# Scores of the fifth row block: 384 and 256 columns from column 128 on, in place of 512 and 128

### What is the reference?

```python
q = rmsnorm(q, q_rms_w); k = rmsnorm(k, k_rms_w)
bias = -dist[None, :, :] * ALIBI_SLOPES[:, None, None]
scores = jnp.einsum('bthd,bshd->bhts', q, k) * scale + bias[None]
scores = jnp.where(causal[None, None], scores, -jnp.inf)
attn = jax.nn.softmax(scores, axis=-1)
y = jnp.einsum('bhts,bshd->bhtd', attn, v)
```

### What does the change do?

The fifth row block (t = 4, 640 columns) is placed at columns 128 to 768 of the two banks in place of 0 to 640. The bank boundary then divides it into 384 and 256 columns. VectorE reads it from column 128 on. All other row blocks are as before, and the number of matmuls is the same.

```diff
+    def score_parts(t):
+        cuts = [0, 3, 5] if t == HB else [0, min(4, t + 1), t + 1]
+        return [(c, k) for c, k in zip(cuts, cuts[1:]) if k > c]
+
+    def score_at(t):
+        return P if t == HB else 0
...
-                dve.tensor_tensor_reduce(out=srow[:, P * ROW_AT[t]:P * ROW_AT[t] + k], in0=scores[:, 0:k], in1=alibi[:, par, T - k:T],
+                dve.tensor_tensor_reduce(out=srow[:, P * ROW_AT[t]:P * ROW_AT[t] + k], in0=scores[:, score_at(t):score_at(t) + k], in1=alibi[:, par, T - k:T],
...
-                for c0 in range(0, t + 1, 4):
-                    k = slice(c0 * P, min(t + 1, c0 + 4) * P)
+                for first, end in score_parts(t):
+                    k = slice(first * P, end * P)
+                    out_ = scores[:, score_at(t) + first * P:score_at(t) + end * P]
                     for n, (a, b) in enumerate(((qT_hi, kT_hi), (qT_hi, kT_lo), (qT_lo, kT_hi))):
-                        last = pe.matmul(scores[:, k], a[:, par, q], b[:, par, k], start=n == 0, stop=n == 2)
+                        last = pe.matmul(out_, a[:, par, q], b[:, par, k], start=n == 0, stop=n == 2)
```

### What does the profiler show before the change?

How to read it: one execution, slowest core, us unless ns; L and a number is a source line. 1 busy time by engine, 2 the same in 40 slices (tenths; PEclk the granted TensorE clock), 3 DMA queues, 4 the chain that set the end, 5 groups by cost and what they waited for, 6 DMA issues and landing times.

```text
span 709.0 us, 13641 instructions
## 1 busy us (share of the span) xinstructions
PE 666.1 (94%) x4468; PEld 621.2 (88%) x4468; DVE 518.8 (73%) x1218; ACT 461.9 (65%) x1024; POOL 311.3 (44%) x192
## 2 busy tenths in 40 slices
PE   3889987999999999999999999999999999679997
PEld 2678876989999999999999999999999997568886
DVE  6856663568787967878696787868778788876654
ACT  6444734678786777877677776867778675454442
POOL 3286525346353543535344354534445430204662
PEclk9999997999999999999999999999999999999999
DMA  6292000000000000000000000000000000106500
GB/s 199 85 241 85 1 1 22 2 23 8 26 29 9 24 7 22 7 30 22 7 22 7 22 14 23 22 7 22 7 0 7 8 1 1 48 0 184 146 31 30
DMA packets 18319, 25.78 MB, mean 36 GB/s; under 512 B 2704, under 2 KB 10096, under 8 KB 18288
## 3 DMA queue, kind: packets, MB, share of 16 engines
q1 hardware_dynamic: 18288, 25.38, 12.4%
HBM read 24.26 MB, written 1.11 MB: 36 GB/s over the span
## 4 chain that ended last, share of the span: by engine, by line
PE 82%; DVE 8%; ACT 5%; issue 3%; POOL 1%; DMA 0%; DVEq 0%; ACTq 0%
PE ps L1154 19%; PE ps L1186 14%; PE ps L1135 13%; PE ps L1070 11%; PE ps L1164 8%; PE ps L1103 6%; PE ps L1224 5%; PE ps L1205 4%; PE ps L1049 1%; DVE bn L746 1%; DVE pT_lo L921 1%; DVE x L977 1%; ACT srow L624 1%; DVE srow L762 1%; ACT pT_hi L637 1%
## 5 line engine op out<-in xcount | busy, mean ns | idle before, releaser
L921 DVE TENSOR_TENSOR pT_lo<-ps,pT_hi 128x512 fp32r<-128x512 f32 (+1 forms) x192 | 101.9, 552 | 68.1 <-ACT pT_hi L637 68.1
L453 POOL TENSOR_TENSOR sq<-qkv 128x1024 f32<-128x1024 f32 x32 | 60.8, 1899 | 154.9 <-ACT qkv L631 154.9
L631 ACT ACTIVATE qkv<-ps 128x384 f32<-128x384 f32 x128 | 62.5, 489 | 91.4 <-PE ps L1154 89.6
L1135 PE MATMUL ps<-kT,qT_hi 128*128 128x512 f32 (+3 forms) x384 | 110.0, 367 | 5.0 <-DVE qT_lo L926 3.2
L624 ACT ACTIVATE srow<-srow,neg_max 128x128 f32<-128x128 f32 (+7 forms) x128 | 99.0, 774 | 17.9 <-DVE neg_max L910 17.1
L910 DVE CUSTOM_DVE_ANT_0 srow<-ps,alibi 128x128 f32<-128x128 f32 (+7 forms) x128 | 96.5, 754 | 5.1 <-issue 5.1
L459 POOL TENSOR_TENSOR qkv<-qkv,qk_r 128x1024 f32<-128x1024 f32 x32 | 60.8, 1899 | 77.9 <-ACT qk_r L651 77.9
L637 ACT ACTIVATE pT_hi<-ps 128x512 fp32r<-128x512 f32 (+1 forms) x192 | 86.2, 484 | 9.9 <-PE ps L1164 9.2
L1154 PE MATMUL ps<-w_hi,xT_hi 128*128 128x384 f32 x256 | 90.3, 353 | 1.4 <-DVE xT_lo L770 1.4
L1186 PE MATMUL ps<-pT_hi,v_hi 128*128 128x256 f32 x320 | 90.0, 281 | 1.5 <-DVE pT_lo L921 1.5
L1186 PE MATMUL ps<-pT_lo,v_hi 128*128 128x256 f32 x320 | 90.0, 281 | 0.0
(11 more groups left out here) (149 smaller groups left out, 1707.3 us busy)
## 6 DMA issues: line engine op xcount, KB each, us to landing
raw<-w_qkv SPq DMA_DIRECT2D x16, 384.0 KB, 2.9
raw<-w_proj SPq DMA_DIRECT2D x16, 128.0 KB, 2.0
qT_hi<-cw_dram SPq DMA_DIRECT2D x8, 256.0 KB, 5.9
qT_lo<-cw_dram SPq DMA_DIRECT2D x8, 224.0 KB, 4.7
raw<-w_down SPq DMA_DIRECT2D x2, 768.0 KB, 6.5
x<-x_in SPq DMA_DIRECT2D x2, 512.0 KB, 4.0
qT_lo<-cw_dram SPq DMA_DIRECT2D x8, 128.0 KB, 4.2
qT_lo<-cw_dram SPq DMA_DIRECT2D x4, 256.0 KB, 4.2
```

The costliest lines, as they stand in the source:

```text
L453: pool.tensor_tensor(sq[:, :, :], qk, qk, ALU.mult).then_inc(s_sq, 1)
L631: act.activation(qkv[:, tb, :], ps[:, M_BANK + tb % 2, 0:3 * D], ACT.Copy).then_inc(s_row, 1)
L921: dve.tensor_tensor(pair_part(pT_lo, t, b0, nb), chunk_bank(t, c, nb), pair_part(pT_hi, t, b0, nb).bitcast(F32), ALU.subtract).then_inc(s_ ...
L1135: last = pe.matmul(scores[:, k], a[:, par, q], b[:, par, k], start=n == 0, stop=n == 2)
```

### What were the times without the change?

| | |
|---|---|
| time, median of 3 runs | 710.98 us (710.72 to 714.47) |
| profiled execution: time / span | 710.76 us / 709.0 us |
| TensorE matmul busy | 666.1 us (94%) |
| VectorE busy | 518.8 us (73%) |
| ScalarE busy | 461.9 us (65%) |
| GpSimd busy | 311.3 us (44%) |
| mean granted TensorE clock | 0.987 |
| chain that ended last | TensorE 82%, VectorE 8%, ScalarE 5% |

### What was predicted before the run?

The prediction took TensorE to bound the attention: 0.16 to 0.18 us saved less 0.02 us added, over 16 heads 2.2 to 2.6 us less, giving 708.7 us, range 707.3 to 710.8 us.

### Faster or slower?

The edit hardly moved the run time (-0.47%).

In 11 runs of each kernel the change took 710.14 us in the median (708.27 to 712.17) and the kernel before 712.18 us (710.13 to 715.73). The ratio is 0.9953 with a 95% interval of 0.9934 to 0.9972: 0.28% to 0.66% faster, or 2.0 to 4.7 us of 712.18. The profiled execution took 708.93 us with a span of 707.2 us, at a mean granted clock of 0.988.

What follows compares the result with a forecast made beforehand.

Steps and rivals of the forecast that it cites:

- TensorE bounds the attention: In all 16 heads: TensorE is busy 94% of the span, so its saving comes off the end nearly whole.
- Three 384-column matmuls in place of 512-column ones: In the fifth row block: 0.17 us each in place of 0.23, saving 0.16 to 0.18 us a head.
- Three 256-column matmuls cost hardly more than three of 128: In the fifth row block: with the first projection 0.53 us against 0.51, adding only 0.02 us.
- VectorE's pass was taken as unchanged: VectorE's pass over the fifth row block: same 640 columns, one bank crossing as before, so no change in time.
- a longer pass from column 128: VectorE's pass costs 134 ns more and sets the pace: 2.1 us, time 713.1 us; slower by over 0.5%: 0.07.
- Some tenths of a microsecond may come back as waits: On TensorE: some tenths of a microsecond of the saving may return as waits on VectorE or ScalarE.

### Why was the prediction right?

**TensorE bounds the attention, so its saving comes off the end.** Borne out. From the first matmul of the first head's fifth row block to the last start of a score matmul in the last head, a stretch with all 16 fifth row blocks, the time fell from 468.9 to 466.4 us, by 2.5 us. One head's timeline shows 0.15 us, and 16 times that is 2.4 us.

**Three 384-column matmuls in place of 512-column ones save 0.16 to 0.18 us a head.** Borne out. The starts went from about 0.23 to about 0.175 us apart; the three took 0.78 us before (344.53 to 345.31) and 0.61 us after (343.57 to 344.18), 0.17 us less.

**Three 256-column matmuls cost hardly more than three of 128 (0.02 us).** Borne out: with the first projection matmul behind them they take 0.53 us (344.18 to 344.71) where it was 0.51. This is the main cause of the result. It is not the number of columns, which is 640 in both kernels, but that 128 columns (0.06 us) are shorter than the load of the next 128 columns of weights (0.11 us), so that each of three narrow matmuls leaves some 0.05 us of the load uncovered, 0.15 us a head; 256 columns (0.12 us) cover it. Two runs show it from both sides; beside them the kernel before took 712.80 us. In the kernel before with the weights of the narrow matmuls halved to 64 columns, which leaves 64 query rows of that part uncomputed, the three matmuls fell from 0.28 to 0.18 us, and the kernel took 711.14 us, a ratio of 0.9973 (0.9955 to 0.9991). There 0.11 us a head came off and not 0.15, as the load behind the last narrow matmul, for the projection, still had 128 columns. With the 256 columns cut into twice 128, three more uncovered loads a head, it took 715.55 us, a ratio of 1.0038 (1.0020 to 1.0055): slower than before the change, although the columns are the same. The Trainium skill, "TensorE: Matmul & The Clock Gate", section "LDWEIGHTS (loading the stationary operand)", gives a weight load's time as proportional to its columns; by its figure 128 columns take 107 ns and 64 take 53 ns, an estimate from that page. The trace agrees for 128 columns, with loads 0.11 us apart. Loads of 64 columns came 0.06 us apart, which is also the pace of the matmuls beside them, so the trace shows only that they take no longer.

**VectorE's pass was taken as unchanged; a longer pass from column 128 was named as the strongest way to a slower kernel.** The pass took 820 ns against 821 ns, so it did not get longer. Nor does the place help: with the block moved to column 384 and still divided into 512 and 128 the kernel took 712.94 us (ratio 1.0005, 0.9986 to 1.0024), while 256 and 384 at column 256 took 710.43 us (0.9970, 0.9948 to 0.9992), as good as the change within the intervals.

**Some tenths of a microsecond may come back as waits.** Idle time ahead of the high-part score matmuls rose from 5.0 to 5.2 us; no more can be ascribed to it. From the last score start to the end of the span it is 110.3 us before (709.0 less 598.7) and 110.9 us after (707.2 less 596.3), which hides 0.6 of the 2.5 us in the two profiled spans. In the traces of four further kernels that tail is between 110.3 and 110.7 us, and what sets it within this band is not shown.

**The time.** Forecast were 708.7 us from a base of 710.98, 2.3 us less. The measured 710.14 us lies beside a base of 712.18 us, 2.0 us less by the medians; the interval of the ratio (2.0 to 4.7 us less) also holds the 2.5 us of the trace. The middle of that interval, 3.3 us, is more than the trace can place: 2.5 us are shown, the rest is within the spread of the runs. The runs also differ in clock: the mean granted clock averaged 0.984 in the 11 runs of the change, and 0.980 in 35 runs of the kernel before. Whether part of the 3.3 us comes from that, and whether the change has a hand in it, is not shown; the 2.5 us stand apart from it, as the clock was 1.00 in both stretches. That 710.14 us lies in the forecast range of 707.3 to 710.8 us owes something to luck, as the base alone came out 1.2 us higher than the one forecast from.

### What carries over to other kernels?

Where a stream of matmuls reloads weights for each, price a matmul by the larger of its columns' time and the load of the next weights, read from starts in the timeline: in this kernel 0.11 us for 128 columns (the load) and 0.12 us for 256 (the columns). A remainder that falls below the load's time is then paid at the load's price, so divide a row that crosses a bank into parts that are all above it (384 and 256, not 512 and 128), by moving where the row starts. Read the price at the matmul after the narrow one too, for the last uncovered load shows only there.

### What did the runs show that was not expected?

Ahead of the first head's fifth row block the granted clock differed between executions, and this moved the span by about as much as the change. The rows give, for a stretch of the span, its length, the busy time of PE, PEld, VectorE, ScalarE and GpSimd (with the count of instructions), and, third from the end, the granted clock. In the kernel with the fifth row block at column 384, divided into 512 and 128 as before, they were:

```profile
118.00:124.00 6.00, 4.42 (x14) 3.51 (x15) 2.55 (x11) 2.31 (x9) 5.78 (x3) 0.57 0.20 66
124.00:130.00 6.00, 6.00 (x24) 5.58 (x25) 1.87 (x5) 2.15 (x6) 0.00 (x0) 0.58 0.01 3
```

In the kernel before they were:

```profile
118.00:124.00 6.00, 4.25 (x15) 3.30 (x14) 2.63 (x11) 2.58 (x9) 6.00 (x4) 0.72 0.17 66
124.00:130.00 6.00, 5.70 (x35) 5.23 (x36) 2.55 (x6) 4.12 (x11) 0.05 (x1) 1.00 0.01 3
```

With the block at column 384, TensorE was most of the time at the lower of its two clock levels (1.2 GHz in place of 2.4), and got through 24 matmuls from 124 to 130 us, where it was 35 in the kernel before. Its fifth row block of the first head then began at 131.91 us in place of 129.78, although its first scores began 0.3 us earlier (117.3 against 117.6): 2.4 us are lost there, ahead of anything that the change touches. In both executions TensorE had stood idle for part of the time just before (busy 11.83 and 11.96 of the 18 us from 100 to 118). Why one got its clock back sooner is not shown.

The distance between starts at the full clock was 0.11 us for a matmul of 128 columns (345.48 to 345.59 before) and 0.23 us for one of 512 (345.08 to 345.31), with a load of 128 columns of weights for each. The Trainium skill, "TensorE: Matmul & The Clock Gate", section "Back-to-back issue gap", has about 81 ns and 131 ns a matmul for a sustained stream of pairs of a weight load and a matmul. The two differ, and for this kernel's operands the measurement decides.
